# An earlier norm step and a semaphore per buffer in attention's opening, and split expert weights kept in DRAM

## The diff under test

In attention's opening the next sequence's normalisation moves: ACT does its `xn` first in the turn instead of late, PE transposes it right after the projections, and DVE takes the statistics of the sequence two ahead at the end of its turn, with GpSimd's shift and the halves of its gather following. The semaphores of the stores of q and k parts become one per part buffer. In the first 8-expert stage the split weights of each expert (1 MB) are stored to DRAM beside the sorted blocks; the second stage loads them back after attention has ended and splits nothing.

```diff
--- before.py
+++ after.py
@@ -131,6 +131,7 @@
...
         xs_rows = nc.dram_tensor("xs_rows", (DROWS, E), F32, kind="Internal").ap()
+        w_keep = nc.dram_tensor("w_keep", (P, NE0 * 4 * HID), F32, kind="Internal").ap()
         ys_rows = nc.dram_tensor("ys_rows", (DROWS, E), F32, kind="Internal").ap()
@@ -356,7 +357,7 @@
...
         moe0_sems, moe1_sems = {}, {}
-        moe0_names = ("pe_step", "act_step", "dve_step", "pool_step", "dve_chain", "w_hi", "w_lo", "w_lo_pool", "sent0", "sent1", "pads",
+        moe0_names = ("pe_step", "act_step", "dve_step", "pool_step", "dve_chain", "w_hi", "w_lo", "w_kept", "sent0", "sent1", "pads",
                       "x_ld0", "x_ld1", "x_ld2", "xT_ps", "up_ready", "act_done", "dve_done", "down_done", "yback", "w_taken")
@@ -690,9 +691,16 @@
...
 
-            def w_lo_pool(g, e):
-                g.wait_ge(s["w_hi"], NE0 * occ + e + 1)
-                nc.gpsimd.tensor_tensor(w_parts[:, e, :, 1, :], w_stage[e % 4], w_parts[:, e, :, 0, :], ALU.subtract).then_inc(s["w_lo_pool"], 1)
+            def keep0(e):
+                cols = slice(e * 4 * HID, (e + 1) * 4 * HID)
+                nc.sync.dma_start(w_keep[:, cols], w_all[:, cols].bitcast(F32)).then_inc(s["w_kept"], 16)
+
+            def reload0(e):
+                if e > 3:
+                    nc.sync.wait_ge(w_staged[e % 4], 32 * 3)
+                for k in range(2):
+                    cols = slice(e * 4 * HID + k * 2 * HID, e * 4 * HID + (k + 1) * 2 * HID)
+                    nc.sync.dma_start(w_all[:, cols].bitcast(F32), w_keep[:, cols]).then_inc(w_staged[e % 4], 16)
 
@@ -804,10 +812,10 @@
...
                     nc.tensor.wait_ge(s["dve_done"], dve_no("xl", prep(i)))
-                    if dense(i) and occ and i > 3:
-                        nc.tensor.wait_ge(s["w_lo_pool"], i - 3)
+                    if dense(i) and occ:
+                        nc.tensor.wait_ge(w_staged[i % 4], 32 * (3 + i // 4))
                     elif dense(i):
-                        nc.tensor.wait_ge(s["w_lo"], NE0 * occ + i + 1)
+                        nc.tensor.wait_ge(s["w_lo"], i + 1)
                     else:
@@ -1014,8 +1022,6 @@
...
                     after_phases(c_, n)
-                    w_hi_act(0)
-                    w_hi_act(1)
                     xh_act(0)
@@ -1035,8 +1041,6 @@
...
                             w_hi_act(4 + i)
-                        if occ and (i, c) in ((0, 1), (0, 2), (1, 3), (2, 1), (2, 2), (3, 2)):
-                            w_hi_act(2 + ((0, 1), (0, 2), (1, 3), (2, 1), (2, 2), (3, 2)).index((i, c)))
                         if (i, c) == (BIAS_AT, 2):
@@ -1072,9 +1076,7 @@
...
                     seq_stats(v, occ, B - 1)
-                    w_lo_dve(v, 0)
                     xl_dve(v, 0)
-                    w_lo_dve(v, 1)
                 for i in range(ALL):
@@ -1082,8 +1084,6 @@
...
                             route_last_dve(v, i, c)
-                            if (i, c) in ((0, 1), (0, 3)):
-                                w_lo_dve(v, 2 + c // 2)
                         else:
@@ -1148,11 +1148,7 @@
...
                     group_send(g, occ, 2, pace=lambda k, m: beside(g, k * 3 // 4, 2))
-                    w_lo_pool(g, 4)
-                    w_lo_pool(g, 5)
                     group_send(g, occ, 3, pace=lambda k, m: beside(g, 12 + k, 2))
-                    w_lo_pool(g, 6)
-                    w_lo_pool(g, 7)
                 g.wait_ge(s["x_ld0"], 16 * (per_ld[0] * occ + 1))
@@ -1174,20 +1170,28 @@
...
             def sync(q_):
+                if occ == 0:
+                    load0(0)
+                    load0(1)
+                after_phases(q_, n)
                 if occ:
-                    q_.wait_ge(x_mix, 2 * B * occ)
-                load0(0)
-                load0(1)
-                after_phases(q_, n)
+                    q_.wait_ge(s["w_kept"], 16 * NE0)
+                    reload0(0)
                 q_.dma_start(b_rows[:, 0:HC * P], a["L0_ffn_b1"]).then_inc(rows_loaded, 16)
                 q_.dma_start(b_rows[:, HC * P:], a["L0_ffn_b2"]).then_inc(rows_loaded, 16)
-                for e in range(2, NE0):
-                    load0(e)
+                if occ:
+                    for e in range(1, NE0):
+                        reload0(e)
+                else:
+                    for e in range(2, NE0):
+                        load0(e)
                 if n == 0:
                     load_weights(q_)
-                q_.wait_ge(s["w_lo"], NE0 if occ == 0 else NE0 + 4)
                 if occ:
-                    q_.wait_ge(s["w_lo_pool"], 4)
+                    for k in range(4):
+                        q_.wait_ge(w_staged[k], 32 * 4)
+                else:
+                    q_.wait_ge(s["w_lo"], NE0)
                 q_.wait_ge(s["act_step"], act_at(occ, "bias"))
@@ -1209,6 +1213,8 @@
...
                     q_.dma_start(rows(ys_rows, i), yb[i % 2]).then_inc(y_stored[i % 2], 16)
+                    if occ == 0 and 2 < i < 3 + NE0:
+                        keep0(i - 3)
 
@@ -1611,7 +1617,7 @@
...
             s = {k: sem(f"p{n}_{k}") for k in names}
-            saved = {c: sem(f"p{n}_{c}_saved") for c in "qk"}
+            saved = {c: [sem(f"p{n}_{c}_saved{i}") for i in range(2)] for c in "qk"}
             ld = [[sem(f"p{n}_qk_loaded{i}{g}") for g in range(H // HG)] for i in range(2)]
@@ -1662,8 +1668,10 @@
...
                     nc.tensor.matmul(bank[to][:], w, x, start=True, stop=True).then_inc(s[ps], 1)
-                for g in parts_due(b):
-                    mT_pe(0, g)
+                if not last_:
+                    if b and parts_due(b - 1):
+                        nc.tensor.wait_ge(s["mT_sb"], parts_due(b - 1)[-1] + 1)
+                    norm_pe(f0 + b + 1)
                 for m in early(b, 0):
@@ -1674,10 +1682,9 @@
...
                     max_pe(0, m)
-                if not last_:
-                    for g in parts_due(b):
-                        nc.tensor.wait_ge(s["mT_sb"], g + 1)
-                    norm_pe(f0 + b + 1)
+                for g in parts_due(b):
+                    nc.tensor.wait_ge(xnT_ready, f0 + min(b + 2, B))
+                    mT_pe(0, g)
                 for m in early(b, 2):
@@ -1694,18 +1701,18 @@
...
                     nc.scalar.activation(dst[:], bank[i][:], ACT.Identity, bias=vecs[:, at:at + 1]).then_inc(s[done], 1)
+                if not last_:
+                    xn_a(f0 + b + 1, b + 1)
                 biased(K_BANK, "kk_ps", kk_sb, V_BK, "kk_sb", "k_ps", b)
                 biased(V_BANK, "vv_ps", vv_sb, V_BV, "vv_sb", "v_ps", b)
+                if not last_:
+                    norm_act(f0 + b + 1, 1 - par)
                 biased(Q_BANK, "q_ps", q_sb, V_BQ, "q_sb", "q_split", b)
...
                 k1_act(b, par)
-                if not last_:
-                    xn_a(f0 + b + 1, b + 1)
                 for g in parts_due(b):
                     mT_act(0, 0, g)
-                if not last_:
-                    norm_act(f0 + b + 1, 1 - par)
                 k2_act(b, par)
@@ -1722,12 +1729,12 @@
...
                 nc.scalar.wait_ge(s["q_sb"], 2 * b + 1)
-                need(nc.scalar, saved["q"], 16 * b)
+                need(nc.scalar, saved["q"][par], 16 * (b // 2))
                 nc.scalar.copy(parts["q"][par][:, 0, :], q_sb[:]).then_inc(s["q_sb"], 1)
...
                 nc.scalar.wait_ge(s["k_sb"], b + 1)
-                need(nc.scalar, saved["k"], 16 * b)
+                need(nc.scalar, saved["k"][par], 16 * (b // 2))
                 nc.scalar.copy(parts["k"][par][:, 0, :], k_sb[:]).then_inc(s["k1"], 1)
@@ -1753,8 +1760,6 @@
...
                     split_k2(v, b - 1, 1 - par)
-                if not last_ and not first_:
-                    norm_a(v, f0 + b + 1, b + 1)
                 early_dve(v, b, 0)
@@ -1770,6 +1775,8 @@
...
                     combine(v, occ0, b + 2)
+                if b + 2 < B:
+                    norm_a(v, f0 + b + 2, b + 2)
                 early_dve(v, b, 2)
@@ -1789,13 +1796,15 @@
...
                     stored_by(nc.gpsimd, occ0, b + 3)
-                    gather(nc.gpsimd, occ0, b + 3)
+                    gather(nc.gpsimd, occ0, b + 3, FIRST_HALF)
                     y_wait(nc.gpsimd, occ0)
+                    shift_a(f0 + b + 2)
+                    gather(nc.gpsimd, occ0, b + 3, SECOND_HALF)
                     return
...
                     gather(nc.gpsimd, occ0, b + 3, FIRST_HALF)
-                if not last_:
-                    shift_a(f0 + b + 1)
+                if b + 2 < B:
+                    shift_a(f0 + b + 2)
                 if b + 3 < B:
@@ -1808,7 +1817,7 @@
...
                     nc.sync.wait_ge(s[c + "_split"], b + 1)
-                    nc.sync.dma_start(scratch[c][b:b + 1].rearrange("o j p t -> p (o j) t"), parts[c][par][:]).then_inc(saved[c], 16)
+                    nc.sync.dma_start(scratch[c][b:b + 1].rearrange("o j p t -> p (o j) t"), parts[c][par][:]).then_inc(saved[c][par], 16)
```

(4 more changed lines are left out.)

## What the kernel has to compute

```python
x = x + 0.5 * _L0_ffn_ref(_layernorm(x), ...)      # 8 experts, top 2   (first "moe0" stage)
x = x + _L0_attn_ref(_layernorm(x), ...)           # 16 heads           ("attn" stage)
x = x + 0.5 * _L0_ffn_ref(_layernorm(x), ...)      # the same weights   (second "moe0" stage)
x = x + 0.5 * _L1_ffn_ref(...)                     # 16 experts, "moe1"
x = x + _L1_attn_ref(...)                          # state space, "ssm"
x = x + 0.5 * _L1_ffn_ref(...)                     # "moe1"

def _L0_attn_ref(x, ...):                          # x: 8 sequences x 512 tokens x 128
    q = heads(x @ Wq + bq)
    k = heads((x @ Wk + bk) @ Wl + bl)
    v = heads((x @ Wv + bv) @ Wl + bl)
    attn = softmax(q @ k.T * scale)
    return (attn @ v) @ Wo + bo

def _L0_ffn_ref(x, ...):                           # 8 experts, 128 -> 512 -> 128
    weights = top2(softmax(x @ w_router))
    h = gelu(x @ w1[i] + b1[i]);  out_i = h @ w2[i] + b2[i]
    return sum_i weights[:, i] * out_i
```

## Baseline

| | |
|---|---|
| median of 3 runs | 1595.19 us (1587.63 to 1614.31) |
| profiled execution | 1574.23 us, span 1572.5 us |
| mean granted TensorE clock | 0.939 |
| PE busy | 1312.4 us, 83% |
| DVE busy | 1203.0 us, 77% |
| ACT busy | 917.3 us, 58% |
| GpSimd busy | 450.4 us, 29% |
| chain that ended last | PE 59%, DVE 20%, ACT 10%, issue 6%, SP queue 4% |

### Profiler output for the unedited kernel

One profiled execution on the slowest core, in us unless ns is written; L12 is line 12 of the kernel. 1 busy time (PEld: TensorE's weight loads), 2 busy tenths in 40 slices (PEclk: granted clock), 3 DMA queues, 4 the chain that ended last, 5 costly groups with the idle time before them and its releaser, 6 DMA issues.

```text
span 1572.5 us, 20692 instructions
## 1 busy us (share of the span) xinstructions
PE 1312.4 (83%) x6518; PEld 774.9 (49%) x6518; DVE 1203.0 (77%) x2587; ACT 917.3 (58%) x1447; POOL 450.4 (29%) x581
## 2 busy tenths in 40 slices
PE   3488999656788887888876999978999888879998
PEld 3366787322122222222235877765666544556665
DVE  5578998479799999998437898977778665678875
ACT  4386776443577787776866777743334366534342
POOL 6762445661000000121236333721451110201100
PEclk9999999777699999998978999989999999999999
DMA  8141222341111110110121112225553211044354
GB/s 285 49 139 54 73 82 75 99 148 63 40 38 37 32 36 29 48 48 14 39 69 61 49 61 81 78 74 114 115 129 74 43 28 35 1 109 92 73 109 108
DMA packets 85033, 115.08 MB, mean 73 GB/s; under 512 B 17204, under 2 KB 41236, under 8 KB 84924
## 3 DMA queue, kind: packets, MB, share of 16 engines
q1 hardware_dynamic: 77756, 99.06, 23.0%
q0 software_dynamic: 7168, 14.69, 3.1%
HBM read 78.04 MB, written 32.77 MB: 70 GB/s over the span
## 4 chain that ended last, share of the span: by engine, by line
PE 59%; DVE 20%; ACT 10%; issue 6%; SPq 4%; DMA 1%; another core or an unknown queue 1%; POOL 1%; DVEq 0%; ACTq 0%; POOLq 0%
PE bank L1413 7%; PE bank L1989 6%; PE pair L799 5%; PE pair L801 5%; PE pair L800 5%; DVE shared L1929 5%; PE pair L1329 4%; PE pair L1331 4%; PE pair L1330 4%; PE pair L1971 3%; ACT shared L1979 3%; PE pair L1923 3%; DVE shared L855 2%; PE bank L871 1%; DVE x_res L303 1%
## 5 line engine op out<-in xcount | busy, mean ns | idle before, releaser
L1929 DVE TENSOR_REDUCE shared<-pair 128x2 f32<-128x1024 f32 x256 | 305.6, 1219 | 36.5 <-PE pair L1923 30.8
L1979 ACT ACTIVATE shared<-pair 128x1024 f32<-128x1024 f32 x256 | 258.5, 1023 | 84.6 <-PE pair L1971 82.7
L855 DVE TENSOR_TENSOR shared<-shared 128x512 fp32r<-128x512 f32 x232 | 200.7, 873 | 64.1 <-ACT shared L845 48.3
L799 PE MATMUL pair<-shared 128*128 128x512 f32 x464 | 196.7, 424 | 12.4 <-issue 7.5
L1380 ACT ACTIVATE shared<-pair 128x512 f32<-128x512 f32 x144 | 85.7, 595 | 182.9 <-PE pair L1331 175.5
L800 PE MATMUL pair<-shared 128*128 128x512 f32 x464 | 186.3, 402 | 0.0
L801 PE MATMUL pair<-shared 128*128 128x512 f32 x464 | 186.2, 401 | 0.0
L1329 PE MATMUL pair<-shared 128*128 128x512 f32 x288 | 155.8, 541 | 6.2 <-DVE shared L1363 6.0
L589 POOL DMA_INDIRECT xs_rows<-shared,slots x112 | 117.0, 1045 | 130.5 <-ACT shared L1979 69.6
L1989 PE MATMUL bank<-shared 128*9 128x512 f32 x1024 | 145.2, 641 | 9.9 <-ACT shared L1979 9.9
L840 ACT ACTIVATE shared<-pair,shared 128x512 f32<-128x512 f32 x168 | 115.9, 690 | 62.2 <-PE pair L801 56.3
(11 more groups left out here) (343 smaller groups left out, 2306.8 us busy)
## 6 DMA issues: line engine op xcount, KB each, us to landing
shared<-p_coef_rows SPq DMA_DIRECT2D x64, 512.0 KB
shared<-xs_rows SPq DMA_DIRECT2D x42, 256.0 KB, 2.7
ys_rows<-shared SPq DMA_DIRECT2D x42, 256.0 KB
xs_rows<-shared SPq DMA_DIRECT2D x1, 5376.0 KB, 17.4
staged<-in_L_ffn_w SPq DMA_DIRECT2D x16, 256.0 KB
shared<-in_L_ffn_w SPq DMA_DIRECT2D x16, 256.0 KB
p_q_parts<-shared SPq DMA_DIRECT2D x8, 384.0 KB
p_k_parts<-shared SPq DMA_DIRECT2D x8, 384.0 KB
```

The source lines that it names most:

```text
L799: nc.tensor.matmul(out_bank, w_hi, x_hi, start=start, stop=False)
L855: nc.vector.tensor_tensor(hl[u % RING][:], hid[u % RING][:], hh[u % RING][:], ALU.subtract).then_inc(s["dve_done"], 1)
L1929: nc.vector.tensor_reduce(mneg[:, i, 2 * c:2 * c + 2], pair_of("max", b, m)[:], AX_X, ALU.max, negate=True).then_inc(s["mx_read"], 1)
L1979: nc.scalar.activation(probs[st % 2][:, 2 * p:2 * p + 2, :], pair_of("exp", b, 2 * st + p)[:], ACT.Exp, scale=scale).then_inc(s["exp_done" ...
```

## On the chip

New time over old: 1.0064, so slower.

| | before | after |
|---|---|---|
| median of 40 runs each | 1584.46 us (1565.27 to 1614.31) | 1595.45 us (1578.9 to 1616.73) |
| ratio after to before | | 1.0064, 95% interval 1.0041 to 1.0086 |
| span of the profiled execution | 1572.5 us | 1582.6 us |
| mean granted TensorE clock | 0.939 | 0.934 |
| first projection to the table load of the first exponential (the opening) | 283.6 to 403.8: 120.2 us | 287.7 to 420.8: 133.1 us |

The change made the kernel slower by about 10 us of 1584 (0.64%, from 6.5 to 13.6 us). All that and more is lost in attention's opening.

A forecast was written before the change was run, and what follows sets the result against it. The prediction took attention's opening as a latency chain first and DVE-bound later. Its likeliest 3 us loss there and 3 us saved in the second 8-expert stage summed to 0: 1594 us against 1595, range 1573 to 1612.

The forecast's parts named there:

- would hang on the shift: Attention's opening: with xn first in ACT's turn, the key bias waits for a shift whose statistics end DVE's previous turn.
- the loop would take 15 us per turn: Attention's opening: statistics-to-statistics loop, 15 us without early maxima, 17 to 20 with them, against 14.7 us between key biases.
- the sum for the opening: Attention's opening: store waits removed against the moved norm; between 10 us saved and 10 lost, likeliest 3 lost.
- some 10 us of vanished store waits: Attention's opening: the split semaphore removes ACT's 6.56 us store wait in sequence 3 and shorter ones, perhaps 10 us.
- the prediction's bound of 10 for the opening: Attention's opening: at worst 10 us lost.
- The way to a faster kernel that it named: Norm loop hidden under early maxima, store waits gone, DVE's opening idle 20 us less, dense stage 8 us shorter: 1567 us.
- 3 us saved in the second 8-expert stage: Second 8-expert stage: net 3 us saved by dropping casts and subtractions, after a later start.
- its start some 3 us later: Second 8-expert stage: expert 0's split weights load only after attention, 1 MB in 3.3 us plus latency, about 3 us later.
- DVE's stretched operations: Second 8-expert stage: about 5.7 us of stretching goes with GpSimd's subtractions, some 4 on the path; about 2 more with casts.
- the 8 stores in the first stage: First 8-expert stage: the stores of split weights fit beside its products.

## Review

### Why the prediction was wrong

**The measured outcome and its cause.** The kernel became about 10 us slower, 1595.45 against 1584.46 us (ratio 1.0064, 1.0041 to 1.0086). The cause is the move of the norm step: it closes a loop through four engines (DVE's statistics, GpSimd's shift, ACT's xn, PE's transposes and products, and DVE again), which stretches attention's opening, from the first projection to the table load of the first exponential, from 120.2 to 133.1 us. With that move alone the opening took 133.5 us and the kernel was 1.0094 times as long (1.0059 to 1.0129); with everything but that move the opening took 119.3 us and the ratio was 0.9982 (0.9925 to 1.004). ACT waited six times, 29.8 us in all, for the shift that GpSimd makes of DVE's statistics.

**The prediction said that the key bias (ACT's first operation on a sequence's projections) would hang on the shift, and that the loop would take 15 us per turn without early maxima and 17 to 20 with them.** It was right: the turns in question, from key bias to key bias, measure 15.4 and 14.7, then 17.5, 19.9 and 22.0 us, the last one 2 us over. The chain that ended last in the changed kernel passes this crossing (start us, us, what), here from the end of one statistics to xn:

```profile
329.80 0.39 DVE mv L204 x4
...
330.27 0.57 POOL shift L1790
...
331.22 1.05 POOL rs_y L188
...
332.34 0.21 POOL shift L1793
...
332.57 0.03 ACT xn L1696
```

Then come xn and its transposes, key bias, key and value products (PE does both in order behind those transposes), DVE's value copy, splits, combine and the statistics of the sequence two ahead. Doing a step earlier in the text of each engine's program did not make it earlier in time: its input is the last thing another engine makes in the turn before. Where only ACT and PE went back to the old order, and DVE and GpSimd kept the new one, the opening fell to 119.8 us. Where DVE did its 2.5 us of splits after the statistics, it fell to 126.6 us, although a cast that waits for the splits still stood before xn.

**The step that failed is the sum for the opening: 3 us lost as the likeliest, where 13 were.** It set some 10 us of vanished store waits against the loop; and it held the loop's 15 us against one turn of 14.7 us, which had a store wait of 2.8 us in it, where its neighbours took 10.8 and, with a wait of 6.6 us, 17.5 us. The five turns in question took 76.0 us before, store waits and all. Two turns of 15 and three of 17 to 20 us, its own figures, are 81 to 90 us: 5 to 14 us lost, with nothing left to credit. Measured were about 89 us. The waits did vanish, 14.4 us of them, but they brought next to nothing in the opening, in either order. In the new order the longer turns hide the stores anyway: with the norm's move and the old semaphore ACT waited 0.8 us for them. In the old order the new semaphore alone left the opening at 121.1 us: the turn with the long wait became 4.9 us shorter and the two behind it 5.2 us longer together. DVE had put 4.4 us of work off into them and was busy 15.8 of 16.2 and 19.5 of 22 us; some 2.0 us of the 5.2 were a longer wait for a product that ran at a granted clock of 0.58 instead of 0.75. With the new semaphores and only DVE's and GpSimd's part of the move, the sixth key bias stood 7.1 us earlier behind the first than before, and the seventh only 0.6 us: DVE's put-off work took the gain back. Two effects that cover the same stretch were added as if each were on the path alone. The loss of 13 us lies outside the prediction's bound of 10 for the opening as well, which was set by the same credit. The way to a faster kernel that it named, DVE's idle time in the opening shorter by 20 us, did not come about: that idle time grew by 13 us.

**The prediction said 3 us saved in the second 8-expert stage, with its start some 3 us later.** The saving came as said, and the later start cost 1.9 us instead of 3: from attention's end to the last up product 218.2 became 215.3 us. The three kernels without kept weights took 218.2, 220.1 and 223.0 us, the five with them 215.3 to 216.7, so the saving may be nearer 4 us. With the kept weights alone the whole took 0.9971 of the time (0.9931 to 1.0011). DVE's stretched operations were GpSimd's doing as said: 2.35 us at 841.24 us beside a subtraction of 2.41 us from 841.12 us; after, without the subtraction, the same operation takes 0.19 us (at 854.10 us). How much of the saving comes from these and how much from the casts is not separated. The Trainium skill, in "SBUF — State Buffer", section "Summary: rules for kernel authors", says that where a DVE operation has two SBUF inputs and the GpSimd operation beside it reads SBUF, the second to issue is held until the first has finished. This trace agrees: the DVE operation started 0.12 us after the subtraction and ended 0.06 us after it, where its neighbours take 0.19 us.

**The prediction said that the 8 stores in the first stage fit beside its products.** It was right: in the 90 us around the stores (170 to 260 us) PE did 444 products and was busy 88.8 us both in the kernel before, at 82 GB/s of DMA, and in the changed one, at 179 GB/s. From the first up product to the first projection the changed kernel took 217.2 us against 213.5, but the difference lies ahead of the stores: from 110 to 170 us it did 246 products against 262, at a granted clock of 0.94 against 1.00. Over all kernels that length goes from 213.5 to 232.2 us without stores and from 214.5 to 232.4 with them.

**The predicted total, 1594 us, lay by chance near the measured 1595.45 us.** It was argued from three runs of before with a median of 1595, and forecast no change; 40 runs put before at 1584.46 us. What counts is the difference, about 0 forecast and 10 us measured.

### What stays open

The semaphore per buffer alone made the kernel 0.9925 times as long (0.9882 to 0.9968), some 12 us, while its opening was no shorter; its medians, 1577.56 against 1584.05 us, differ by 6.5 us only. The profiles do not show where that gain lies. The later part of attention took 404.6 us in that run against 411.6 in the profile of before, but it took 404.1 us with the kept weights alone, where attention is the code of before. Nor are the profiled executions typical: that of the semaphore kernel took 1588.0 us, 10 us above its median, and that of before 1574.2 us, 10 us below. Beside the kept weights the semaphore brought nothing that shows: 0.9982 (0.9925 to 1.004) with both, 0.9971 (0.9931 to 1.0011) with the kept weights alone. So how much of the gain is real is open.

Also open is how much the clock adds to the later turns. The granted clock in the last two of them was 0.67 and 0.58 in the changed kernel against 0.75 and 0.75 before. It cannot make up the 13 us: with ACT and PE back in the old order these two turns had 0.70 and 0.62, and the opening took 119.8 us.

### What to carry to other kernels

Before a step is moved up in one engine's program, write down what makes its input, on which engine, and what stands before that in its turn: if the round comes back to the step itself, its length is the new period, and no engine's busy share will show it. Saved waits and added chains in one stretch are not added up; ask which of them still ends last once the other is there. If a step has to stand early, put what feeds it ahead of work that nothing on the round needs, as with the splits here (6.5 us of 13), and look whether that work comes back to the round by another engine's order.

### What the runs showed that was not expected

The first 20 us of exponentials ran at a granted clock of 0.50, the lower of TensorE's two levels (1.2 GHz), in the kernel before and in that with the norm's move alone, and at a mean of 0.81 to 0.82 in the six others: the full change, the semaphore alone, the kept weights alone, and the three variants of the full change. The windows view (span, then PE, PEld, DVE, ACT and GpSimd busy, clock, DMA share, GB/s) of the kernel before:

```profile
403.80:423.80 20.00, 17.26 (x74) 2.63 (x74) 14.33 (x20) 11.20 (x12) 0.00 (x0) 0.50 0.14 45
```

and of the kernel after:

```profile
420.80:440.80 20.00, 15.70 (x100) 3.61 (x100) 17.30 (x23) 14.41 (x16) 0.00 (x0) 0.81 0.16 54
```

At 0.50 PE was busy 17.3 of the 20 us and did 74 products, at 0.81 busy 15.7 us with 100. Part of the 5.6 us that the changed kernel takes back behind its opening comes from here; why the clock rose earlier in some kernels is not settled. The first stage varied more, and not with its code. The kernel with the kept weights alone and the changed kernel with xn at its late place share it; in one the first up product started at 63.5 us and PE then stood still from 69 to 79 us, in the other it started at 81.3 us, and the first projection came at 295.9 and 295.8 us. In the changed kernel it came at 287.7 us. Differences of this kind between single executions are larger than most of what is compared here, which is why the cause above rests on the opening alone and on the totals of many executions.
